# Attention scores by parity of head on 64-row halves, values without a block diagonal

### Which function is being tuned?

```python
h = frames(x) * hanning @ W + b                       # 64 x 59 x 256
q, k, v = split(layernorm(h) @ W_qkv + b_qkv)         # 16 heads x 16
energy = einsum('bqhe,bkhe->bqhk', q, k)
attn = softmax(energy, axis=-1) / sqrt(256)
out = einsum('bihv,bvhd->bihd', attn, v)
h = h + out @ W_out + b_out
h = h + expert_layer(layernorm(h))   # top-1 of 8, capacity 100
```

### What was edited?

The scores run over 64 rows (four heads) instead of 128. Each matmul gives two heads of one parity for one batch: 118 moving columns, a 64x64 stationary block, 16 matmuls per pair of batches instead of 4. Even heads land in output partitions 0 to 63, odd heads in 64 to 127; the batches alternate in the columns. A transpose of two neighbouring column blocks of the probabilities then has each batch's keys in that batch's own 64 rows, so the values are used where they stand: no block diagonal, no transfers of values, and 32 matmuls of 18 moving columns per pair instead of 16 of 34. The transposes of the probabilities use one PSUM bank instead of two, in two halves, with the token product of another pair between them; the bank so freed goes to the weighted values. The columns of the attention output come in another order, and the value bias and the rows of `W_out` are laid out to match on the host, before the launch.

```diff
-VW = 2 * HD + 2
+PP = HP // 4
+VW = HD + 2
-        v = [sb(f"v{j}", [P, HP, 2, HD]) for j in range(2)]
+        v = [sb(f"v{j}", [P, HEADS, VW]) for j in range(2)]
-        kdiag = [sb(f"kdiag{j}", [P, KC * 2, HG, TOK]) for j in range(2)]
-        vdiag = [sb(f"vdiag{j}", [P, 2, HP, VW]) for j in range(2)]
+        kdiag = [sb(f"kdiag{j}", [P, 2, PP, KC * 2, TOK]) for j in range(2)]
...
-        ps_s = ps("ps_s", [P, KC, 512])
-        ps_pT = ps("ps_pT", [P, HP, P])
+        ps_s = ps("ps_s", [P, 2, HG, HALF])
+        ps_pT = ps("ps_pT", [P, HP // 2, P])
...
-        ps_o = ps("ps_o", [P, 512])
-        ps_pv = ps_o[:, 0:HP * VW].rearrange("q (p v) -> q p v", p=HP)
+        ps_o2 = ps("ps_o2", [P, 2, 512])
+        ps_o = ps_o2[:, 0, :]
+        ps_pv = ps_o2[:, :, 0:HP * VW].rearrange("q b (i v) -> q b i v", i=HP)
...
-            def spread_v(u):
-
-                after(sp, v_copied, u)
-                for b in range(2):
-                    r = 1 - b
-                    sp.dma_start(vdiag[u.par][HALF * r:HALF * r + HALF, b, :, HD * r:HD * r + HD],
-                                 v[u.par][HALF * b:HALF * b + HALF, :, r, :]).then_inc(s_vdiag[u.par], 16)
...
             def values(u):
                 after(act, v_done, u)
-                after(act, v_ready, u - 2, 2)
-                after_dma(act, s_vdiag, u - 2, 2)
-                nc.scalar.copy(v[u.par][:].rearrange("k p r d -> k (p r d)"), ps_t[:, 0:HID]).then_inc(v_copied, 1)
-
-            def diagonal_values(u):
-
-                after(act, v_copied, u)
                 after(act, pv_done, u - 2)
-                for b in range(2):
-                    rows = slice(HALF * b, HALF * b + HALF)
-                    nc.scalar.copy(vdiag[u.par][rows, b, :, HD * b:HD * b + HD], v[u.par][rows, :, b, :]).then_inc(v_ready, 1)
+                nc.scalar.copy(v[u.par][:, :, 0:HD], ps_t[:, 0:HID].rearrange("k (h d) -> k h d", h=HEADS)).then_inc(v_ready, 1)
...
                 for g in range(KC):
                     for b in range(2):
-                        last = nc.tensor.matmul(ps_s[HALF * b:HALF * b + HALF, g, 0:HG * TOK],
-                                                qk[u.par][:, g, HALF * b:HALF * b + HALF],
-                                                kdiag[u.par][:, 2 * g + b, :, :].rearrange("p h k -> p (h k)"), start=True, stop=True)
+                        for r in range(2):
+                            rows = slice(HALF * r, HALF * r + HALF)
+                            for c in range(2):
+                                last = nc.tensor.matmul(ps_s[HALF * c:HALF * c + HALF, r, g * 2 * PP:(g + 1) * 2 * PP, :].rearrange(
+                                                            "q (i b) k -> q i b k", b=2)[:, :, b, 0:TOK],
+                                                        qk[u.par][rows, g, HALF * b:HALF * b + HALF],
+                                                        kdiag[u.par][rows, c, :, 2 * g + b, :], start=True, stop=True)
                 last.then_inc(score_done, 1)
 
-            def transpose_probs(u):
-                after(pe, pT_ready, u - 1, KC)
-                for p in range(HP):
-                    if p % (HP // KC) == 0:
-                        pe.wait_ge(prob_ready, u.n * KC + p // (HP // KC) + 1)
-                    last = nc.tensor.transpose(ps_pT[:, p, :], prob[u.par][:, 2 * p:2 * p + 2, :].rearrange("q h k -> q (h k)"), ident[:])
-                    if p % (HP // KC) == HP // KC - 1:
-                        last.then_inc(pT_done, 1)
+            def transpose_probs(u, r):
+                if r == 0:
+                    after(pe, pT_ready, u - 1, 2)
+                else:
+                    pe.wait_ge(pT_ready, u.n * 2 + 1)
+                pe.wait_ge(prob_ready, u.n * 2 + r + 1)
+                for i in range(HP // 2):
+                    j = r * HG + 2 * i
+                    last = nc.tensor.transpose(ps_pT[:, i, :], prob[u.par][:, j:j + 2, :].rearrange("q b k -> q (b k)"), ident[:])
+                last.then_inc(pT_done, 1)
 
             def weighted_values(u):
-                after(pe, v_ready, u, 2)
-                after_dma(pe, s_vdiag, u, 2)
+                after(pe, v_ready, u)
                 after(pe, attT_low_ready, u - 1)
-                for g in range(KC):
-                    pe.wait_ge(pT_ready, u.n * KC + g + 1)
-                    for p in range(g * HP // KC, (g + 1) * HP // KC):
-                        for b in range(2):
-                            last = nc.tensor.matmul(ps_pv[HALF * b:HALF * b + HALF, p, :], probT[u.par][:, p, HALF * b:HALF * b + HALF],
-                                                    vdiag[u.par][:, b, p, :], start=True, stop=True)
+                for r in range(2):
+                    pe.wait_ge(pT_ready, u.n * 2 + r + 1)
+                    for g in range(KC):
+                        for pp in range(PP):
+                            i = (r * KC + g) * PP + pp
+                            for b in range(2):
+                                rows = slice(HALF * b, HALF * b + HALF)
+                                for c in range(2):
+                                    head = HG * g + 2 * PP * r + 2 * pp + c
+                                    last = nc.tensor.matmul(ps_pv[HALF * c:HALF * c + HALF, b, i, :], probT[u.par][rows, i, HALF * c:HALF * c + HALF],
+                                                            v[u.par][rows, head, :], start=True, stop=True)
                 last.then_inc(pv_done, 1)
...
                 if t.exists():
-                    transpose_probs(t)
+                    transpose_probs(t, 0)
                 if (t + 3).exists() and not (t.n == -2):
                     tokens(t + 3)
                 if t.exists():
+                    transpose_probs(t, 1)
                     weighted_values(t)
                 if (t - 2).exists():
                     counts(t - 2)
```

More of the change, by code:

```diff
@@ L132, in audio_tower @@
         probT = [sb(f"probT{j}", [P, HP, P]) for j in range(2)]
-        rsum = [sb(f"rsum{j}", [P, HP, 2]) for j in range(2)]
+        rsum = [sb(f"rsum{j}", [P, 2, HP]) for j in range(2)]
         att = [sb(f"att{j}", [P, HID]) for j in range(2)]
@@ L181, in audio_tower @@
         s_kdiag = [sem(f"s_kdiag{j}") for j in range(2)]
-        s_vdiag = [sem(f"s_vdiag{j}") for j in range(2)]
         s_stored = [sem(f"s_stored{j}") for j in range(2)]
@@ L214, in audio_tower @@
         xnT_high_ready = sem("xnT_high_ready")
-        v_copied = sem("v_copied")
         v_ready = sem("v_ready")
@@ L291, in spread_k @@
                     src = qk[u.par][rows, KC:2 * KC, :].rearrange("p c (b n) -> p (c b) n", b=2)[:, :, 0:TOK]
-                    sp.dma_start(kdiag[u.par][rows, :, hh, :], src).then_inc(s_kdiag[u.par], 16)
-            def spread_v(u):
-                after(sp, v_copied, u)
-                for b in range(2):
-                    r = 1 - b
-                    sp.dma_start(vdiag[u.par][HALF * r:HALF * r + HALF, b, :, HD * r:HD * r + HD],
-                                 v[u.par][HALF * b:HALF * b + HALF, :, r, :]).then_inc(s_vdiag[u.par], 16)
+                    sp.dma_start(kdiag[u.par][rows, hh % 2, hh // 2 % PP, :, :], src).then_inc(s_kdiag[u.par], 16)
             def store(u):
@@ L323, in step @@
                     spread_k(t + 2)
[L324 to L327, removed]
             steps(step)
@@ L336, in _ @@
             nc.gpsimd.memset(eps[:], EPS).then_inc(s_zeroed, 1)
-            for t_ in vdiag + prob + [carry]:
+            for t_ in prob + [carry]:
                 last = nc.gpsimd.memset(t_[:], 0.0)
@@ L437, in transposed_att @@
                 after(act, out_done, u - 2)
-                nc.scalar.copy(attT[u.par][:], ps_o[:, 0:HID]).then_inc(attT_ready, 1)
+                nc.scalar.copy(attT[u.par][:].rearrange("f c (b q) -> f b c q", b=2),
+                               ps_o[:, 0:HID].rearrange("f (b c q) -> f b c q", b=2, c=2)).then_inc(attT_ready, 1)
             def evacuate_qk(u, chunks, ready):
@@ L468, in transposed_probs @@
                     part = slice(g * HP // KC, (g + 1) * HP // KC)
-                    nc.scalar.copy(probT[u.par][:, part, :], ps_pT[:, part, :]).then_inc(pT_ready, 1)
+                    nc.scalar.copy(probT[u.par][:, part, :], ps_pT[:]).then_inc(pT_ready, 1)
             def transposed_xn(u):
@@ L499, in step @@
                     gate_sum(t - 2)
-                if (t + 1).exists():
-                    diagonal_values(t + 1)
                 if (t - 1).exists():
@@ L526, in low_att @@
             def low_att(u):
-                low_part(u, attT_ready, ps_o[:, 0:HID], attT[u.par][:].rearrange("f c q -> f (c q)"),
-                         attT_low[u.par][:].rearrange("f c q -> f (c q)"), attT_low_ready)
+                low_part(u, attT_ready, ps_o[:, 0:HID].rearrange("f (b c q) -> f b c q", b=2, c=2),
+                         attT[u.par][:].rearrange("f c (b q) -> f b c q", b=2),
```

(28 more changed lines are left out.)

### What does the profiler show before the change?

The page is one execution under the profiler, slowest core; times in us unless marked ns, Lnnn a source line. Parts: engine busy times, 40 slices in busy tenths (PEclk is TensorE's granted clock), DMA queues, the critical chain, the costliest instruction groups (busy, mean ns, idle before and its releaser), DMA issues.

```text
span 364.6 us, 9388 instructions
## 1 busy us (share of the span) xinstructions
PE 316.6 (87%) x3086; PEld 255.6 (70%) x3086; DVE 270.8 (74%) x882; ACT 190.4 (52%) x578; POOL 150.8 (41%) x302
## 2 busy tenths in 40 slices
PE   4337799999999999999999999999999999998752
PEld 1326578777777777888777777777788877776541
DVE  2322577888888888888888888888888888887754
ACT  1004555555556556666555555665666655555421
POOL 6033344444444444444444444444444444432121
PEclk9999999999999999999999999999999999999975
DMA  6930111122111111121112222111211111222100
GB/s 131 219 119 10 27 22 24 35 38 37 36 23 33 32 35 33 36 36 35 35 33 38 38 36 36 19 33 34 36 35 35 35 36 34 37 36 37 24 14 30
DMA packets 61616, 15.06 MB, mean 41 GB/s; under 512 B 55552, under 2 KB 61184, under 8 KB 61440
## 3 DMA queue, kind: packets, MB, share of 16 engines
q1 hardware_dynamic: 61568, 14.46, 20.7%
HBM read 4.28 MB, written 4.19 MB: 23 GB/s over the span
## 4 chain that ended last, share of the span: by engine, by line
PE 37%; DVE 31%; POOL 13%; issue 9%; DMA 5%; SPq 3%; ACT 1%; DVEq 0%; POOLq 0%
PE ps_qk L768 15%; PE ps_p L736 13%; POOL rstd L348 9%; DVE xn L642 6%; DMA qkvb<-in_L_attn_b_qkv 4%; DVE stat L565 4%; DVE h L563 4%; PE ps_t L760 4%; POOL veps L346 3%; DVE stat L637 3%; DVE h L633 3%; DVE mv L557 3%; PE ps_s L782 2%; PE ps_o L811 2%; DVE ghit L624 2%
## 5 line engine op out<-in xcount | busy, mean ns | idle before, releaser
L346 POOL TENSOR_TENSOR veps<-mv,eps 128x1 f32<-128x1 f32 x64 | 13.2, 206 | 140.1 <-DVE mv L557 140.1
L768 PE MATMUL ps_qk<-xnT,wqkv 128*128 128x128 f32 x512 | 64.4, 280 | 1.7 <-ACT xnT L475 1.7
L768 PEld LDWEIGHTS ps_qk<-xnT,wqkv 128*128 128x128 f32 x512 | 61.5, 196 | 2.4 <-ACT xnT L475 2.2
L475 ACT COPY xnT<-ps_t 128x256 f32<-128x256 f32 x32 | 11.9, 373 | 92.7 <-PE ps_t L760 92.7
L782 PE MATMUL ps_s<-kdiag,qk 128*64 128x472 f32 x256 | 57.7, 572 | 2.3 <-DMA kdiag<-qk 2.3
L419 ACT ACTIVATE prob<-shifted 128x472 f32<-128x472 f32 x64 | 35.2, 597 | 38.3 <-DVE shifted L609 38.3
L442 ACT ACTIVATE qk<-ps_qk,qkvb 128x128 f32<-128x128 f32 x128 | 39.9, 368 | 6.4 <-PE ps_qk L768 6.4
L383 POOL TENSOR_TENSOR y<-y_raw,expb 128x256 f32<-128x256 f32 x32 | 23.3, 728 | 41.4 <-ACT y_raw L457 41.4
L760 PEld LDWEIGHTS ps_t<-ident,xn 128*128 128x128 f32 x64 | 6.8, 145 | 46.7 <-DVE xn L642 36.8
L609 DVE TENSOR_TENSOR shifted<-ps_s,top 128x472 f32<-128x472 f32 x64 | 38.3, 640 | 0.0
L348 POOL TENSOR_TENSOR rstd<-veps,half_exp 128x1 f32<-128x1 f32 x64 | 36.2, 566 | 5.0
(11 more groups left out here) (93 smaller groups left out, 691.6 us busy)
## 6 DMA issues: line engine op xcount, KB each, us to landing
kdiag<-qk SPq DMA_DIRECT2D x256, 14.8 KB, 1.9
out<-res SPq DMA_DIRECT2D x32, 128.0 KB, 2.0
vdiag<-v SPq DMA_DIRECT2D x64, 32.0 KB, 2.2
xT<-in_x SPq DMA_DIRECT2D x2, 960.0 KB, 12.2
wqkv<-in_L_attn_W_qkv SPq DMA_DIRECT2D x1, 768.0 KB, 13.9
wtok<-in_L_tok_W SPq DMA_DIRECT2D x1, 256.0 KB, 2.9
wout<-in_L_attn_W_out SPq DMA_DIRECT2D x1, 256.0 KB, 12.9
wffn<-in_L_ffn_w_expert SPq DMA_DIRECT2D x1, 256.0 KB, 12.5
```

The costliest lines, as they stand in the source:

```text
L768: last = nc.tensor.matmul(ps_qk[:, m, :], wqkv[:, c, P * m:P * m + P], xnT[u.par][:, c, :], start=(c == 0), stop=(c == KC - 1))
```

### How fast was the old version?

| what | before |
|---|---|
| median of 3 runs | 365.88 us |
| profiled execution, its own time | 366.34 us |
| its span | 364.6 us |
| TensorE matmul busy | 316.6 us (87%) |
| VectorE busy | 270.8 us (74%) |
| ScalarE busy | 190.4 us (52%) |
| GpSimd busy | 150.8 us (41%) |
| chain that ended last | PE 37%, DVE 31%, POOL 13%, issue 9%, DMA 5% |
| mean granted TensorE clock | 0.982 of full speed |

### What happened to the run time?

Slower: a run takes 1.0% more time than it did.

The changed kernel takes 368.27 us (median of 17 runs, 367.0 to 374.05), the kernel before 364.72 us in the same comparison (17 runs, 363.36 to 367.21). The ratio is 1.0102, 95% interval 1.0078 to 1.0125: 1% slower. One of the 17 runs of the changed kernel (374.05 us) and one of the nine of the kernel with the gate's sum early (372.17 us) were disturbed, and neither is in a ratio.

What follows compares the result with a forecast made beforehand. The prediction took a loop through VectorE and GpSimd, 9.87 us per pair, as the bound. The score gain adds nothing; values 0.5 us longer delay `xn` by 0.05 to 0.1 us per pair, 2 to 3 us in all: 368 us, range 362 to 386.

Steps and rivals of the forecast that it cites:

- The period is a loop through VectorE and GpSimd, and a shorter score stage only adds idle time before `xn`: Steady pair of 9.87 us: `rstd`, `xn`, transposes, projection, next statistics set it; scores fall 1.80 to 1.1 us without gain.
- Diagonal copies and value transfers are not on the loop: Steady part: removing these copies and transfers was to leave the loop through VectorE and GpSimd untouched; no size given.
- The values cost 0.5 us more: Weighted values on TensorE, 64 instructions instead of 32: between +0 and +1.13 us per pair, estimated at +0.5 us.
- The later transposes of `xn2` delay `xn`, 0.05 to 0.1 us per pair: VectorE before `xn`: a 0.5 us shift exceeds some 0.45 us free, costing 2 to 3 us over 32 pairs.
- The second half of the probabilities waits for a copy, but the token product covers it: Transposed probabilities: the second half's new wait for a copy was to be covered by the token product; no size given.
- If matmuls on different 64x64 quarters of the array overlap so well that even the values shrink, 361 us: Rival: early transposes of `xn2` relieve VectorE by 0.15 us per pair, giving 361 us; faster by over 1% got 0.15.

### Why was the prediction nearly right, and where its reasons were wrong?

The forecast was 368 us with a range of 362 to 386 us, and the kernel took 368.27 us, 1.0% above the kernel before (interval 0.8 to 1.25%). Part of the hit is luck: the forecast added some 2 us to a kernel before of 365.88 us, the median of three runs, and in the comparison that one took 364.72 us, so the loss was 3.55 us. The direction and the order of size were right, and the reason given for them was not; the loss has two parts.

**Main cause: a longer step through ScalarE.** With one PSUM bank for the transposed probabilities, the second half of them is transposed behind the token product, 0.67 us that ends at 182.84 in one steady pair, and ScalarE's copy of it starts only then, at 182.86, after 0.75 us of waiting. In ScalarE's order the queries and the gate's sum stand behind that copy, and the sum is out at 184.17; in VectorE's order the reciprocal of that sum, at 184.26, stands ahead of the aggregation of the statistics on which GpSimd's inverse deviation and then `xn` depend. Statistics to aggregation went from 0.54 to 0.62 us, and the period of the steady part from 9.87 to 9.93 us, 1.75 us over 28 steps of the 3.5 us that the profiles show behind the first scores. With the gate's sum moved ahead of that copy, and nothing else changed, both went back: 0.54 us, and a period of 9.85 us.

**Second cause, less firmly shown: TensorE at its lower clock in the sparse steps.** With the scores at 1.04 instead of 1.80 us, and a longer wait for a copy of probabilities in the last steps (0.73 instead of 0.39 us), TensorE has less to do at both ends. The granted clock from 32 to 48 us was 0.79 in the changed kernel and 1.00 in the kernel before. It was at half level, 1.2 of 2.4 GHz, behind an idle stretch of 2.31 us in which the keys were awaited, and the stretch from the first scores to the next step's query and key product took 12.90 us. With ten matmuls of zeros (fillers) in that wait it took 10.19 us, which is less than the 11.39 us of the kernel before: there the change gains 1.2 us, and the low clock took 2.7 us back in this execution. In other profiles the low stretch came near the end, alone or as well: with the gate's sum early the clock was 0.89 from 32 to 48 us and 0.76 from 335 to 349 us, and the stretch from the last query and key product to the end took 42.46 instead of 40.07 us.

All five profiles of the new layout without fillers at both ends have one or both stretches below full clock; the two with such fillers, and the kernel before with and without them, were at 0.99 or 1.00 in both. Fillers at both ends brought the ratio from 1.010 to 1.007, and together with the early gate sum to 1.003, while the same kind of fillers made the kernel before 0.2% slower (interval 0.0 to 0.4%).

That the low clock costs time in a stretch is shown by the durations at either level. What is not shown is why it falls in this layout. The wait of 2.3 us stands in both kernels. And with only the transposes of `xn2` moved, which changes nothing on TensorE up to there, the first scores were at full clock without any filler, and that stretch took 10.39 us. So the place changes from one execution to another, and one profile of each kernel can't say how often it is hit. The run times decide nothing here either: the mean granted clock was about 0.945 in most of the 17 runs of the changed kernel and 0.958 or 0.986 in most of the 38 runs of the kernel before that were recorded beside the experiments, but single runs do not follow it (the changed kernel took 367.78 us at 0.944 and 371.45 us at 0.962).

Step by step:

- *The period is a loop through VectorE and GpSimd, and a shorter score stage only adds idle time before `xn`.* Right. The scores lost 0.76 us per pair (forecast 0.7), TensorE's wait for `xn` grew from 0.46 to 0.68 us, and nothing came out of it.
- *Diagonal copies and value transfers are not on the loop.* Right in the steady part: ScalarE's busy time fell by 11.5 us and the period grew.
- *The values cost 0.5 us more.* Too high: 1.40 against 1.13 us, +0.27. One instruction comes every 1.40 / 64 = 22 ns instead of 35 ns.
- *The later transposes of `xn2` delay `xn`, 0.05 to 0.1 us per pair.* This is the step that failed. The size fits the measured 0.06 us by chance. Moved between the halves of the values, 0.7 us earlier, the transposes changed nothing (9.92 us). Only after the gate's sum was early did the same move give 0.02 us (9.83 against 9.85 us). What set `xn` in their place is the inverse deviation, late by the gate's sum: it ended at 184.85 + 0.56 = 185.41, and `xn` started at 185.45. The low part, 185.10 + 0.42 = 185.52 in the same pair, was VectorE's instruction just before `xn`, so the trace alone allowed either reading. The forecast also put the copy of the transposes on VectorE; the row it read is ScalarE's, and only the low part is VectorE's.
- *The second half of the probabilities waits for a copy, but the token product covers it.* Wrong on both sides. TensorE waits 0.23 us in a steady step and 0.73 us in each of the last three, where there is no token product (the kernel before waits 0.39 us for its copy there); and ScalarE, which the forecast did not follow at all, carries the delay on.
- *The granted clock stays as it is.* The forecast took this for given without saying it. The two comparisons with fillers put its cost at about 0.3%, with intervals that overlap.
- *If matmuls on different 64x64 quarters of the array overlap so well that even the values shrink, 361 us.* The condition did not come true: the values grew, by 0.27 us, less than the assumed 0.5.

Of the 1.0%, 0.28% (0.04 to 0.53%) is left with the gate's sum early and the fillers in. The fillers' own cost may be in it: the kernel before with fillers took 364.92 us in the same comparison and this kernel 364.75 us. The longer waits for the copies of halves in the last steps may be in it too, but no run took them out; that stays open. The ratios of single variants overlap in their intervals, so the split between the causes rests on the periods and the clock of the profiles, and on the two pairs of ratios only as far as they agree.

### What carries over to other kernels?

When an engine's output is cut in two and something is put between the halves, follow every engine that handles the halves in order, and ask what stands behind the second half in its queue: here a 0.2 us reduction for a quite different part of the kernel was pushed onto the loop that sets the period. When two paths end within about 0.1 us of each other, as the low part and the inverse deviation did, the trace cannot say which one holds; moving each by itself does. A fall of TensorE's clock at the ends of a pipeline can cost nearly as much as the change under test, here 2.7 us in one execution against 3.55 us: read the granted clock by stretch of the first and last steps, not its mean alone, and in more than one execution before a layout is blamed for it.

### What did the runs show of the hardware?

Small matmuls on quarters of the array (64x64) came faster than ones on its column halves (128x64): 64 instructions with 64x64 weights and 18 columns took 1.40 us, 22 ns each, where 32 with 128x64 weights and 34 columns had taken 1.13 us, 35 ns each. The scores, 32 instructions of 118 columns on 64x64 tiles, took 1.04 us, 33 ns each, where 8 of 472 columns on 128x64 had taken 1.80 us, 225 ns each. That is 3776 columns in both, at 0.28 and at 0.48 ns per column. The Trainium skill, "TensorEngine Tiling (Array Packing)", section "Key Properties", says that different tiles can load weights and multiply in parallel; these rows agree.

The clock showed two levels: the same 32 score instructions took 1.04 or 1.85 us, and the same 16 of the query and key product 2.05 or 3.71 us, and 3.49 us where the level fell within them. The Trainium skill, "TensorE: Matmul & The Clock Gate", section "What's actually happening", names the two as 1.2 and 2.4 GHz; the granted clock of 0.5 and 1.0 in the traces agrees. Not expected was how the low level moves about. Behind the same TensorE instructions and the same wait of 2.31 us for the keys, the first scores and the product behind them were both at the low level in the profile of the changed kernel (1.85 and 3.71 us), the product alone with the gate's sum early (1.04 and 3.49 us), and neither with the transposes of `xn2` moved (1.04 and 2.05 us).
